# Four-layer sequence kernel, one core: the order of the last tile's downward pieces, and where the first two exact units stand

### What is the reference?

```python
x = _layernorm(x + _L0_attn_ref(x, Wq, bq, Wk, bk, Wv, bv, ln_g, ln_b, Wo, bo))
x = _layernorm(x + _L0_ffn_ref(x, gate_w, w1, w2, w3))
x = _layernorm(x + _L1_attn_ref(x, Wq, Wk, Wv))
x = _layernorm(x + _L1_ffn_ref(x, W1, b1, phases, w_real, w_imag, W2, b2))

# the experts, in _L0_ffn_ref; cw holds two non-zero weights per token
h = _silu(jnp.einsum('td,edh->teh', xf, w1)) * jnp.einsum('td,edh->teh', xf, w3)
y = jnp.einsum('teh,ehd->ted', h, w2)
out = jnp.einsum('te,ted->td', cw, y)
```

### What was edited?

The pieces of the last tile run from the last expert to the first. Unit 0 stands behind piece 29 and unit 1 behind piece 30, in place of both behind piece 31. The exponentials of units 0 to 4 wait for piece 27 (the two last experts done), that of unit 5 for the last piece. The first value products wait for the mix of tiles 0 to 2, those of tile 1 for the mix of tile 3. VectorE copies the first value products between the third and the last stage of the normalisation. It acts on the last three of the four elements, each working on the back half of the element before.

```diff
@@ -131,6 +131,7 @@
 DOWN_PIECES = NT * E * 2
 DOWN_FIRST, DOWN_SKIP = 2, (0, 11, 21)
 DOWN_EARLY, DOWN_LATE = 21, 24
+UNITS_FROM, UNITS_BESIDE, SLOTS_FREE = 28, (29, 30), 5
 LN_STAGES = 4
 X3_EARLY = 3
 OUT_AT = 17
@@ -360,6 +361,7 @@
         act_pT = sem("act_pT")
         ch_first = sem("ch_first")
         pe_down = sem("pe_down")
+        pe_down_free = sem("pe_down_free")
         pe_x2 = sem("pe_x2")
         pe_s1 = sem("pe_s1")
         pe_pT = sem("pe_pT")
@@ -742,6 +744,8 @@
 
                 act.wait_ge(pe_unit, NQ * b + n + 1)
                 if n == 0 and not first(b):
+                    act.wait_ge(pe_down_free, b)
+                if n == SLOTS_FREE and not first(b):
                     act.wait_ge(pe_down, NT * b)
                 if first(b) and n in (4, 7):
                     act.wait_ge(w_lo, 2 if n == 4 else 4)
@@ -1125,9 +1129,11 @@
                         if first(b):
                             pe.wait_ge(act_mrow, 2)
                         else:
-                            pe.wait_ge(dve_y2, 2 * b)
+                            pe.wait_ge(dve_y2, 2 * b - 1)
                     elif t == 1 and first(b):
                         pe.wait_ge(act_mrow, 3)
+                    elif t == 1:
+                        pe.wait_ge(dve_y2, 2 * b)
                     elif t == 2:
                         pe.wait_ge(dve_o, NT * b + 1)
                     elif t == 3:
@@ -1197,6 +1203,10 @@
                 if t == 0:
 
                     e, half = n % E, n // E
+                elif t == NT - 1:
+
+                    e = E - 1 - e
+                first_e, last_e = (E - 1, 0) if t == NT - 1 else (0, E - 1)
                 if n == 0:
 
                     pe.wait_ge(dve_hid, NM * b + OUT_AT + 2)
@@ -1205,10 +1215,12 @@
                 for j in ((0, 1, 2), (3, 4, 5))[half]:
 
                     last = mm(ps[:, DOWN_BANKS[t], cols(e)], hidT[:, EXPERT_TILES[e][j], cols(t)],
-                              down[:, e * (FULL + 1) + j, :], start=(e == 0 and j == 0),
+                              down[:, e * (FULL + 1) + j, :], start=(e == first_e and j == 0),
                               stop=(j == FULL), skip_group_check=True)
-                if e == E - 1 and half:
+                if e == last_e and half:
                     last.then_inc(pe_down, 1)
+                elif n == UNITS_FROM - 1:
+                    last.then_inc(pe_down_free, 1)
 
             def project1(b, k):
 
@@ -1395,9 +1407,12 @@
                         if n == DOWN_LATE:
                             transpose_max(b)
                         experts_down(prev, n)
+                        if n in UNITS_BESIDE:
+                            exact_unit(b, UNITS_BESIDE.index(n))
 
                 for n in range(0 if first(b) else NQ):
-                    exact_unit(b, n)
+                    if n >= len(UNITS_BESIDE):
+                        exact_unit(b, n)
                     for step in range(NS - 1):
                         if PV_AT[step] == n:
                             values(b, step)
@@ -1757,7 +1772,9 @@
                     ve.bn_stats(stats[1][:, t, :], res[:, t, :])
                 mix(b, (NT - 1,))
                 dve.wait_ge(dve_y2, 2 * (b + 1))
-                layer_norm(b, back, 1, res, x2, var_x2, root_x2, dve_x2, tiles=(NT - 1,))
+                layer_norm(b, back, 1, res, x2, var_x2, root_x2, dve_x2, range(LN_STAGES - 1), (NT - 1,))
+                uT_out(b + 1, 0)
+                layer_norm(b, back, 1, res, x2, var_x2, root_x2, dve_x2, (LN_STAGES - 1,))
 
             def x2T_out(b):
                 dve.wait_ge(pe_x2, 4 * b + 1)
@@ -1917,8 +1934,8 @@
                     max_parts(b, front, NG, slice(0, NT))
                 if has_back:
                     norm_x2(prev)
-                uT_out(b, 0)
                 if first(b):
+                    uT_out(b, 0)
                     uT_out(b, 1)
                 divide(b, 0)
                 if has_back:
```

### What does the profiler show before the change?

How to read it: one execution, slowest core, us unless ns; L and a number is a source line. 1 busy time by engine, 2 the same in 40 slices (tenths; PEclk the granted TensorE clock), 3 DMA queues, 4 the chain that set the end, 5 groups by cost and what they waited for, 6 DMA issues and landing times.

```text
span 511.5 us, 8229 instructions
## 1 busy us (share of the span) xinstructions
PE 480.6 (94%) x3132; PEld 352.4 (69%) x3141; DVE 356.4 (70%) x897; ACT 243.0 (47%) x401; POOL 84.3 (16%) x123
## 2 busy tenths in 40 slices
PE   7978988999999999999999999999999889999985
PEld 4743327889854467889854567889854477899865
DVE  5389746549965588669955688679955668654677
ACT  4373765440047757630047757530058627530364
POOL 7256321000002222000003211000004111000111
PEclk9879999999999999999999999999999989999999
DMA  2720321600000014010000015000000000000000
GB/s 78 212 112 5 102 54 47 129 2 0 1 5 1 0 28 115 15 42 1 1 5 0 1 28 122 8 21 2 1 4 1 1 1 2 0 22 1 1 1 21
DMA packets 15710, 15.26 MB, mean 30 GB/s; under 512 B 4257, under 2 KB 14312, under 8 KB 15384
## 3 DMA queue, kind: packets, MB, share of 16 engines
q1 hardware_dynamic: 15128, 11.86, 9.5%
q0 software_dynamic: 544, 2.88, 1.6%
HBM read 11.73 MB, written 2.82 MB: 28 GB/s over the span
## 4 chain that ended last, share of the span: by engine, by line
PE 70%; DVE 17%; ACT 6%; issue 4%; POOL 2%; DMA 1%; SPq 0%; POOLq 0%; DVEq 0%; ACTq 0%
PE ps L1207 13%; PE ps L996 8%; PE ps L997 8%; PE ps L998 8%; DVE negmax L1624 7%; PE ps L1136 7%; PE ps L1110 6%; PE ps L1042 5%; ACT hidT L751 3%; PE ps L1038 2%; PE ps L1299 2%; POOL ln_s L618 1%; PE ps L1014 1%; PE ps L1273 1%; PE ps L1224 1%
## 5 line engine op out<-in xcount | busy, mean ns | idle before, releaser
L1624 DVE TENSOR_REDUCE negmax<-ps 128x2 f32<-128x768 f32 (+3 forms) x88 | 96.8, 1124 | 17.9 <-PE ps L1042 16.4
L751 ACT ACTIVATE hidT<-ps 128x1024 f32<-128x1024 f32 x80 | 78.8, 1028 | 44.3 <-PE ps L1110 44.1
L1207 PE MATMUL ps<-down,hidT 128*128 128x128 f32 x768 | 97.7, 275 | 0.0
L1207 PEld LDWEIGHTS ps<-down,hidT 128*128 128x128 f32 x768 | 94.7, 191 | 1.5
L1732 DVE TENSOR_TENSOR hidT<-silu,ps 128x512 f32<-128x512 f32 x88 | 59.3, 684 | 38.4 <-PE ps L998 31.8
L782 ACT ACTIVATE silu<-ps 128x512 f32<-128x512 f32 x88 | 52.2, 597 | 54.2 <-PE ps L998 54.1
L618 POOL TENSOR_TENSOR ln_s<-ln_s,power 128x1 f32<-128x1 f32 (+2 forms) x33 | 23.8, 720 | 313.4 <-DVE ln_s L1571 244.2
L996 PE MATMUL ps<-x_hi,up_hi 128*128 128x512 f32 x176 | 70.8, 402 | 2.0 <-DVE x_lo L1686 1.1
L998 PE MATMUL ps<-x_hi,up_lo 128*128 128x512 f32 x176 | 68.7, 390 | 0.0
L997 PE MATMUL ps<-x_lo,up_hi 128*128 128x512 f32 x176 | 68.7, 390 | 0.0
L1042 PE MATMUL ps<-kstack,q_rest 96*128 96x256 bf16 (+2 forms) x192 | 51.8, 337 | 0.0
(11 more groups left out here) (257 smaller groups left out, 722.6 us busy)
## 6 DMA issues: line engine op xcount, KB each, us to landing
q_rest<-q_scr SPq DMA_DIRECT2D x12, 288.0 KB
hidT<-in_L_ffn_w POOLq DMA_DIRECT2D x2, 1408.0 KB, 9.7
down<-in_L_ffn_w SPq DMA_DIRECT2D x4, 320.0 KB, 4.1
q_scr<-qparts SPq DMA_DIRECT2D x12, 96.0 KB, 2.2
xin<-in_L_attn_x SPq DMA_DIRECT2D x4, 256.0 KB, 3.5
q_head<-q_scr SPq DMA_DIRECT2D x9, 96.0 KB
kstack<-k_scr SPq DMA_DIRECT2D x27, 32.0 KB
out<-y SPq DMA_DIRECT2D x3, 256.0 KB, 2.3
```

Of the source, the lines that this page charges most:

```text
L751: sc.activation(probs[:, slot(n), :].rearrange("p (a n) -> p a n", a=2), ps[:, pair:pair + 2, :], ACT.Exp, scale=SCALE0).then_inc(act_exp, 1)
L1207: last = mm(ps[:, DOWN_BANKS[t], cols(e)], hidT[:, EXPERT_TILES[e][j], cols(t)], down[:, e * (FULL + 1) + j, :], start=(e == 0 and j == 0) ...
L1624: ve.tensor_reduce(negmax[:, qt, h0:h0 + 2 * hn].rearrange("p (a h) -> p a h", a=2), ps[:, pair:pair + 2, 0:hn * n].rearrange("p a (h n) - ...
```

### What were the times without the change?

| | |
|---|---|
| time, median of 3 (lowest to highest) | 512.98 us (511.98 to 513.17) |
| profiled execution: its time, its span | 513.24 us, 511.5 us |
| mean granted TensorE clock | 0.986 |
| busy: PE, PEld | 480.6 us (94%), 352.4 us (69%) |
| busy: DVE, ACT, POOL | 356.4 us (70%), 243.0 us (47%), 84.3 us (16%) |
| chain that ended last: PE, DVE, ACT, issue | 70%, 17%, 6%, 4% |

### What was expected?

TensorE was taken to set the time; 0.42 us of waiting plus perhaps 0.05 to 0.1 us, once in each of three elements, gave about 1.4 us less. Forecast 511.5 us, range 510.4 to 513.0.

### What happened to the run time?

The edit hardly moved the run time (-0.38%).

The changed kernel took 511.05 us in the median of 11 executions (509.4 to 513.14), beside 513.17 us of the kernel before (11 executions, 511.7 to 514.92). The ratio is 0.9962, with a 95% interval of 0.9945 to 0.998: 1.0 to 2.8 us less. The profiled execution took 510.27 us, with a span of 508.4 us.

A forecast was written before the change was run, and what follows sets the result against it.

The forecast's parts named there:

- The size for one element: Units 2 and 3 in each element: 0.42 us of waiting goes, with perhaps 0.05 to 0.1 us more.
- passes the shift on: Behind the units: TensorE stays bound by its own work, so the time gained per element should reach the end.
- once in each of three elements: Gain counted in each of three elements: 3 x 0.42 to 3 x 0.5, about 1.4 us.
- just in time: Unit 0's new start, 259.6 us: q_head transfers land in 1.7 us, at 259.6 us at the latest.
- The other two paths: Last tile's mix to x2 and its transposes, 1.7 us later, and VectorE's early value-product copy: both still fit.
- the reason given: x2 comes at about 267.5, its transposes start at 268.72 or 0.4 us sooner; the copy lies in VectorE's root wait.

### Why the prediction held, and what it left out

The kernel became 0.38% faster (511.05 us beside 513.17, ratio 0.9962, interval 0.9945 to 0.998); 511.5 us had been forecast, with a range of 510.4 to 513.0. That the two numbers lie so close is in part luck: the stretches on which the change acts gave 0.76 us where about 1.4 us had been forecast, and where the rest of the 2.1 us between the medians came from is open.

**Main cause, shown.** The exact units are score products that TensorE computes into two alternating pairs of PSUM banks, from which ScalarE takes the exponentials. TensorE used to stand still in front of unit 2, which needs the banks that the exponential of unit 0 reads. With pieces of the down-projection put between and behind units 0 and 1, the wait is gone. The stretch from the transpose of the row maxima to the transposes of x2 fell from 13.70 us to 13.22 and 13.23 us in elements 2 and 3. With everything of the change kept and only the two units put back behind the last piece, the stretches took 13.71 us again, and the time was that of before (ratio 1.0006, interval 0.999 to 1.0023).

**The size for one element held, in elements 2 and 3.** Forecast were 0.42 us of waiting in front of unit 2 and 0.05 to 0.1 us at the next unit; the traces show 0.47 to 0.48 us. That behind this TensorE passes the shift on also held: the 100 us between the stretches took 100.2 us before and after. What follows the last stretch took 128.86 us before, and 128.80 and 127.33 us in the two profiles of the changed kernel.

**The step that failed: "once in each of three elements".** The gain was counted three times. The risk was named, that the small transfers which unit 0 needs land "just in time", but all three elements were priced by element 2's landing of 1.7 us. In element 1 they landed in 2.8 us (median of three), TensorE waited about 0.5 us, and the stretch grew from 13.71 to 13.90 us; a second profile of the same kernel had 13.95 us, with a landing of 2.2 us and a wait of 0.55 us. In the profiled execution the three stretches thus give 0.48 + 0.47 - 0.19 = 0.76 us in sum, and not 1.4 us. The late landing was already in the trace of before, where TensorE did not wait for it; the one element whose rows had been read, the second, did not show it. These are the transfers of 141.12 to 148.12 us in the kernel before:

```profile
q8 instruction: 1, 0.02, 1.3%
...
q_head<-mparts SPq DMA_DIRECT2D x3, 4.0 KB, 2.2
```

**What goes with the late landing.** In all eight traces (before, after and the six experiments) the transfers of element 1 land in 2.2 us or more, and one load of instructions, 16 KB, runs 2.0 to 3.0 us behind the start of the stretch, while they are on their way. In elements 2 and 3 of the same traces they land in 1.7 us, and no such load runs in the first 7 us; where one falls into the stretch at all, it runs 9.75 us or more behind its start. That is an association; the load was not moved to test it. The Trainium skill, "Runtime: NRT & Kernel Launch", section "Instruction fetch mechanics", has the instruction memories refilled in blocks of 16 KiB by the sequencer's own DMA queue; the size agrees with the profile's 24 transfers of instruction queue q8, 0.39 MB in all, 16 KB each, but not with the 14 of the other instruction queue, q14, which moved 0.11 MB, 8 KB each.

**The other two paths were safe, for the reason given.** The first is the mix of the last tile, on which the normalised result x2 and its transposes hang: forecast 1.7 us later, it came 1.7 us later against the row maxima's transpose (7.72 us behind it, 5.99 before), and x2 was still done at 265.38 us, ahead of the transposes at 266.18 us. The second is VectorE's earlier copy of the value products, which ran while VectorE waited for GpSimd's root. What the prediction did not say is what that copy's place is worth: put back behind the normalisation, it held TensorE for 0.70 us in element 2, and the stretches of elements 2 and 3 took 13.99 and 14.00 us, longer than before the change.

**The size of the whole is not fully accounted for.** Two sets of executions put the time at 0.9964 (0.9946 to 0.9982) and 0.9962 (0.9945 to 0.998) of that before, that is 1.6 and 2.1 us between the medians, at least 0.9 us by the intervals. The stretches give 0.70 and 0.76 us. The start and the end of the program vary more than that from one profiled execution to the next: over the eight profiles (before, after and six experiments) the start took 138.19 to 141.41 us, in no order that follows the edits, and the end 127.25 to 128.95 us. The shorter end, 1.5 us less, came in two kernels with early units in elements 2 and 3 (the changed kernel in its second profile, and the changed kernel with element 1 left as before), but not in the first profile of the changed kernel, nor with VectorE's copy put back behind the normalisation. In that end the granted clock is what differs. The first line is of the kernel before, the second of the changed kernel in its second profile, 30 to 40 us behind the last stretch:

```profile
412.64:422.64 10.00, 9.75 (x53) 8.67 (x53) 5.63 (x23) 2.96 (x7) 1.43 (x3) 0.86 0.00 1
```

```profile
411.77:421.77 10.00, 9.73 (x57) 8.04 (x57) 6.88 (x28) 3.90 (x8) 2.56 (x3) 1.00 0.00 1
```

The mean granted clock was 0.86 in the one, so part of those 10 us ran at the lower of the two levels (1.2 of 2.4 GHz), and 1.00 in the other. The record has the mean granted clock of the single executions too. It was 0.988 or more in 14 of the 23 executions of the changed kernel and in 15 of the 58 of the kernel before that it lists (the limit was chosen with the numbers in view). At 0.988 itself the spans of the changed kernel have a median of 509.3 us (13 executions) and those of before one of 510.45 us (8). So a part of the difference between the medians may go with a more frequent higher clock, though the clock averaged over all executions hardly differs (0.985 and 0.986 in the two sets of the changed kernel, 0.985 before). Whether the earlier units bring that about, and whether it accounts for the missing microsecond, stays open.

### What carries over to other kernels?

Where two buffers alternate between TensorE and an engine that empties them, look at the start of the sequence: here it paid 0.42 us once. One filler may only move the wait to the next unit: with unit 0 alone ahead of the last piece the stretch still took 13.65 us, with both units followed by a piece of 0.67 us each 13.22 us. Such filler is free only as long as what it delays has slack: with VectorE's copy left behind the delayed normalisation the stretch took 13.99 us, so the work that queues behind the delayed work is to be moved in the same change. And a transfer that lands just in time is to be looked at in each repetition of the stage, since 1.7 us in two elements did not tell of 2.2 to 2.8 us in the third.

### What did the runs show of the hardware?

The landing of three transfers of 4 KB was 1.7 us in elements 2 and 3 of every trace read, but 2.2 to 2.8 us in element 1, where a load of instructions ran beside them; in two of the eight profiles the issues themselves took longer there (2.88 us for three in the changed kernel and 2.40 us with the two units put back behind the last piece, in place of 1.84 us). From the start of a unit's last matmul to the start of the first matmul released by its exponential are 1.49 us, of which 1.02 us are the exponential of 128 x 1024 values. One and the same code took 127.33 or 128.80 us for its end, with a granted clock of 1.00 in the first 40 us of it, or of 0.96 in the first 30 and 0.94 in the next 10.
